# A graph transformer layer: neighbour sums three tiles ahead, in three pieces, and the neighbour mean after the softmax

## The chip, the core and the metric

The kernel runs on one core of a Trainium2 chip. The metric is device time in microseconds (us) of one execution. The kernel before took 1333.48 us, the median of three runs (1330.27 to 1333.85). One more execution was profiled: 1331.33 us, of which 1329.6 lie between its first and its last instruction (the span).

The engines are TensorE (PE in the rows; its weight loads are PEld), VectorE (DVE), ScalarE (ACT), GpSimd (POOL) and SyncE (SP, which here only issues DMAs). TensorE's granted clock varies under the throttle; in the profiled execution its mean was 0.81 of full speed.

## What is computed

1250 nodes with 512 features, some 21,000 directed edges sorted by target (each node has an edge to itself). Three branches, cut to what matters:

```python
xn = layernorm(x)
# graph branch: mean over the neighbours of the normalised rows
h = layernorm(xn) * gamma + beta
summed = segment_sum(h[src], dst); cnt = segment_sum(ones, dst)
gnn = relu(summed / maximum(cnt, 1) @ W_l.T + b_l + h @ W_r.T) + xn
# linear attention, 16 heads: q, k = relu(...), v
vk = einsum('bnhc,bnhd->bhcd', [v, 1], k); o = einsum('bnhd,bhcd->bnhc', q, vk)
mix = (o[..., :-1] / (o[..., -1:] + EPS)) @ proj.T + bias
x1 = x + gnn + mix
# product-key experts: 8 heads, two halves of 128, 256 keys each, best 16 of each half
y = layernorm(x1)
q = layernorm(y @ Wq.T + bq) * g + b                # per head, 256 wide
s0, s1 = l2norm(q0) @ l2norm(keys0).T, l2norm(q1) @ l2norm(keys1).T
sc0, ix0 = top_k(s0, 16); sc1, ix1 = top_k(s1, 16)
fs, pos = top_k(all 256 sums sc0 + sc1, 16); fi = (ix0 + ix1)[pos]
w = softmax(fs)
out = x1 + sum over heads and k of gelu(y . down[fi]) * w * up[fi]
```

## The kernel before

The nodes are worked on in ten tiles of 125 rows (T), and the five engines each have their own program, tied together by semaphores.

**Stage 1** (to about 240 us) normalises every tile, makes the five 512 x 512 products and stores W_l times h to DRAM as three bf16 planes side by side (`planes`, 1536 values to a row). It also closes the linear attention's sums. The loads stand at the head of SyncE's program (lines 241 to 252): tile 0 of x, the targets of the edges (`dst_rows`), two weights, tile 1 of x, three weights, the rest. A **prologue** (to about 470 us) then sets up the keys and weights, makes the graph sums of tiles 0 and 1 and the first queries. After it come ten **iterations** i = 0 to 9, in which several tiles are in work: p = i-1, i, n = i+1, n2 = i+2, n3 = i+3. The order of the instructions on each engine is written out by hand, in a function `iteration` for each engine.

**The graph sum of a tile.** A tile's edges come in groups of GC = 6 chunks of 128 edges, three groups to a tile in this graph. For each chunk VectorE makes a one-hot matrix edge by target (`onehots`, line 810, into the ring `D1` with RING = 3 groups), GpSimd fetches the rows of the sources with an indirect DMA into `rows` (`gather_group`, line 365), and TensorE multiplies the one into the other (`gathered_sum`, line 1166): a product of one column for the degree of the node (line 1181, into bank 5 of PSUM) and three of 512 columns for the three planes (line 1184, into bank 7). `rows` holds one group only: chunk u of the next group is fetched when chunk u of the last is summed. Of the three groups of n2, `gather_first` fetches the first at the end of the iteration before, `gather_rest` the others early in the iteration, behind the `stats` of the first two head pairs of n. After the sum come `denominators` (line 1199, attention's divisors, also in bank 5) and, after VectorE's answer, `project` (line 1191).

**An iteration on each engine.**

- TensorE (line 1333): the expert weights of p (`expert_weights`, line 1297: 126 products of 16 columns from one-hots that VectorE made), the graph sum and the denominators of n2, then `body` for n (line 1270): for each of four head pairs j it transposes the queries, makes the scores against the keys (`scores`, line 1246) and the squared norms of the queries (`query_norms`, line 1255), and makes later queries; in between stand the output of p, the projection of n2 (`project`) and the inner products of n with the experts' down rows. Behind the body stand y of n2, the transposed weights of i (bank 7) and the head queries of n2.
- ScalarE: copies the sum out of PSUM (`sums_out`, line 507, with the denominators and the degree), the projection (`projection_out`), the scores (line 553), squares the queries, applies the affine step (line 569), the experts' gelu, the softmax's exponentials and spreads the codes from which VectorE makes one-hots (`spread_codes`).
- VectorE (line 1052): `onehots(n2)`, then sorts the scores of the heads 1 to 7 of i (`sort_scores`, lines 896 to 908: two rounds of best 8, positions, replacement), with `apply_weights(p)` after head 4 and, after head 5, `add_neighbours(n2)` (line 824, which begins with the largest of degree and 1, line 826, and a reciprocal) and `attend(n2)` (line 838, the quotient of attention, with a reciprocal in line 841). Then `pair_and_weigh` (line 921): the sums of pairs, their sort, in it `sum_up(n2)` (line 845) and `norm_x1(n2)` (line 877), the search for the indices (line 957), the softmax (line 976), the first sort of n, and the one-hots of the experts of i (to line 1003).
- GpSimd (line 438): `stats(n, j)` turns the variance of head pair j into inverse deviations, `squares(n, j)` (line 401) squares the queries for the norms, `gather_first` and `gather_rest`, `index_sums` (line 410, the sums of the pair indices of i), `inverse_deviation` of y (line 388), `inverse_norms`.
- SyncE loads the kept rows of a tile (R, x and q) when VectorE is done with those of the tile before.

## Time and profile before

| | before |
|---|---|
| median of three runs | 1333.48 us (1330.27 to 1333.85) |
| the profiled execution | 1331.33 us |
| its span | 1329.6 us |
| TensorE's mean granted clock | 0.81 |
| PE busy | 978.3 us, 74% of the span |
| DVE busy | 799.1 us, 60% |
| POOL busy | 411.0 us, 31% |
| ACT busy | 318.9 us, 24% |
| moved by DMA | 109.41 MB, 82 GB/s over the span |

How to read it: the busy shares are means over stages with different limits. To 240 us TensorE is nearly always busy; in the prologue every engine waits much; the ten iterations, from about 470 us on, take some 100 us each until the last two, which have less to do. An engine's idle time costs something only where the work that ends last waits for it. In the rows below an instruction stands with its start, its duration, its engine, its line, what it writes and reads, and in square brackets how long the engine had been idle and what ended that.

### The profile page before, as it was taken

The page shows a single profiled execution, that of the slowest core. Times are in us where ns is not written, and L with a number is a line of the kernel's source. Part 1 is how long each engine was busy: PE and PEld are TensorE (multiplying, and loading weights), DVE is VectorE, ACT ScalarE, POOL GpSimd, SP SyncE. Part 2 cuts the span into 40 slices and gives each one's busy share as a digit, 9 for nine tenths or more (in the row PEclk, how much of TensorE's full clock was granted, in tenths as well). Part 3 has the DMA queues.
Part 4 walks back from the last instruction along what each step waited for, and adds up shares of the span by engine and source line. Part 5 has one row for each costly group of instructions (what it writes and reads, how often), then busy time and mean ns, then how long its engine had stood idle before and what let it go on. Part 6 is the DMA issues. An engine that isn't in the chain of part 4 may idle for free.

```text
span 1329.6 us, 16260 instructions
## 1 busy us (share of the span) xinstructions
PE 978.3 (74%) x4692; PEld 601.6 (45%) x4723; DVE 799.1 (60%) x2684; ACT 318.9 (24%) x627; POOL 411.0 (31%) x482
## 2 busy tenths in 40 slices
PE   3899999445596786875895884974974974979525
PEld 1466566112262562552571571561552652557404
DVE  2533331236291691992892893793794794689992
ACT  1111211000141420430530530530520420434220
POOL 3121120344215343343343253253153253232100
PEclk9899999677787867977966967977977977878566
DMA  6511111854204024124024024123113213100000
GB/s 216 150 68 62 51 61 65 306 184 147 94 1 143 24 72 142 32 72 142 31 72 142 31 72 139 34 72 121 52 58 115 72 44 119 60 1 8 1 8 8
DMA packets 29903, 109.41 MB, mean 82 GB/s; under 512 B 3956, under 2 KB 7400, under 8 KB 28432
## 3 DMA queue, kind: packets, MB, share of 16 engines
q0 software_dynamic: 14400, 70.79, 16.6%
q1 hardware_dynamic: 14491, 37.18, 8.6%
q10 hardware_dynamic: 948, 0.79, 0.2%
q8 instruction: 17, 0.28, 0.1%
q14 instruction: 47, 0.38, 0.1%
HBM read 94.65 MB, written 14.08 MB: 82 GB/s over the span
## 4 chain that ended last, share of the span: by engine, by line
PE 36%; DVE 24%; issue 17%; DMA 8%; ACT 6%; POOL 5%; DVEq 2%; POOLq 1%; SPq 0%; ACTq 0%
PE ps L1093 9%; DMA arena<-planes,islot 7%; PE ps L1184 6%; PE ps L1211 5%; DVE arena L901 3%; DVE side L900 3%; DVE side L896 3%; DVE side L905 3%; POOL arena L371 2%; PE ps L1246 2%; PE ps L1118 2%; ACT arena L569 2%; DVE side L908 2%; PE ps L1311 2%; PE ps L1255 2%
## 5 line engine op out<-in xcount | busy, mean ns | idle before, releaser
L371 POOL DMA_INDIRECT arena<-planes,islot x180 | 196.6, 1092 | 179.8 <-PE ps L1184 123.2
L1184 PE MATMUL ps<-arena 128*128 128x512 bf16 x510 | 171.5, 474 | 5.1 <-issue 4.5
L1211 PE MATMUL ps<-wbig,xnT 128*125 128x512 f32 x320 | 157.2, 637 | 4.7 <-ACT xnT L522 4.7
L1303 PE MATMUL ps<-arena 128*128 128x16 f16 x1260 | 118.5, 243 | 27.0 <-issue 19.3
L826 DVE TENSOR_SCALAR cnt<-arena 125x1 f32<-125x1 f32 x10 | 1.5, 153 | 221.9 <-ACT arena L512 221.9
L1303 PEld LDWEIGHTS ps<-arena 128*128 128x128 f16 x1260 | 118.1, 232 | 32.1 <-issue 23.9
L1181 PE MATMUL ps<-onesb,arena 128*128 128x1 bf16 x180 | 33.3, 185 | 107.4 <-DMA arena<-planes,islot 94.5
L1181 PEld LDWEIGHTS ps<-onesb,arena 128*128 x180 | 19.4, 108 | 184.7 <-issue 182.0
L1246 PE MATMUL ps<-knT,side 128*125 128x256 f32 x320 | 92.1, 439 | 13.2 <-ACT side L543 13.2
L1211 PEld LDWEIGHTS ps<-wbig,xnT 128*125 128x125 f32 x320 | 63.3, 204 | 80.5 <-issue 76.8
L510 ACT ACTIVATE arena<-ps 125x512 f32<-125x512 f32 x10 | 6.0, 597 | 359.2 <-PE ps L1188 359.2
L404 POOL TENSOR_TENSOR side<-side 128x500 f32<-128x500 f32 x40 | 53.6, 1341 | 116.8 <-ACT side L543 116.8
L1255 PE MATMUL ps<-ones,side 128*125 128x1 f32 x320 | 50.9, 280 | 50.7 <-POOL side L404 50.7
L1246 PEld LDWEIGHTS ps<-knT,side 128*125 128x125 f32 x320 | 67.6, 217 | 33.5 <-issue 15.2
L328 POOL TENSOR_TENSOR rs<-rs,minus_half 125x2 f32<-125x2 f32 (+1 forms) x60 | 40.7, 678 | 134.8 <-DVE rs L688 112.9
L1255 PEld LDWEIGHTS ps<-ones,side 128*125 128x125 f32 x320 | 54.2, 246 | 57.8 <-POOL side L404 50.5
L1093 PE MATMUL ps<-wbig,xnT 128*125 128x512 f32 x160 | 73.0, 601 | 0.0
L896 DVE MAX8 side<-arena 125x8 f32<-125x256 f32 x160 | 59.4, 413 | 20.6 <-ACT arena L553 20.3
L1184 PEld LDWEIGHTS ps<-arena 128*128 x540 | 47.3, 112 | 47.7 <-issue 32.5
L553 ACT ACTIVATE arena<-ps 125x512 f32<-125x512 f32 x80 | 46.9, 596 | 87.9 <-PE ps L1246 87.9
L900 DVE FIND_INDEX8 side<-side,arena 125x8 uint32<-125x256 f32 x160 | 67.1, 419 | 0.0
L901 DVE MATCH_REPLACE8 arena<-side,arena 125x256 f32<-125x256 f32 x160 | 65.6, 410 | 0.0
(217 smaller groups left out, 1750.2 us busy)
## 6 DMA issues: line engine op xcount, KB each, us to landing
wbig<-in_w_first SPq DMA_DIRECT2D x5, 1024.0 KB, 19.2
wbig<-in_w_ffn SPq DMA_DIRECT2D x5, 1024.0 KB, 13.5
planes<-arena SPq DMA_DIRECT2D x10, 375.0 KB
arena<-planes,islot POOLq DMA_INDIRECT x180, 4.5
R_kept<-arena SPq DMA_DIRECT2D x10, 250.0 KB
x_kept<-arena SPq DMA_DIRECT2D x10, 250.0 KB
q_kept<-arena SPq DMA_DIRECT2D x10, 250.0 KB
arena<-q_kept SPq DMA_DIRECT2D x10, 250.0 KB, 2.7
```

The lines of the kernel that those rows point to most:

```text
L371: nc.gpsimd.indirect_dma_start(rows[:, u, :], None, planes[:, :], bass.IndirectOffsetOnAxis(ap=islot[:, s, u:u + 1], axis=0)).then_inc(row ...
L404: nc.gpsimd.tensor_tensor(v2, vT, vT, ALU.mult).then_inc(v2_ready, 1)
L896: k = [done(nc.vector.max(v[:, 0:8], x)) for x, v, p in pairs]
L900: nc.vector.max_index(p[:, 0:8], v[:, 0:8], x)
L901: k2.append(done(nc.vector.match_replace(x, v[:, 0:8], x, LOWEST)))
L1093: last = nc.tensor.matmul(ps[0:T, bank, :], lhs[:, k, :], w[:, k, :], start=(k == 0), stop=(k == KC - 1))
L1181: nc.tensor.matmul(degree, d_ap, onesb[:, 0:1], start=False, stop=False, skip_group_check=True)
L1184: last = nc.tensor.matmul(ps[:, 7, :], d_ap, rows[:, u, D * j:D * j + D], start=False, stop=False, skip_group_check=True)
L1211: nc.tensor.matmul(ps[0:T, j % 2, :], yT[:, k, :], WqT[:, j, k, :], start=(k == 0), stop=False)
L1246: last = nc.tensor.matmul(ps[0:T, 3 + h, NK * f:NK * f + NK], vT[:, f, h, :], knT[:, f, :], start=True, stop=True)
L1255: last = nc.tensor.matmul(norms[:, c:c + 1], v2[:, f, h, :], ones[:, :], start=True, stop=True)
L1303: last = nc.tensor.matmul(ps[:, 5 + q // 32, 16 * (q % 32):16 * (q % 32) + 16], Lh_flat[:, q::64], Hh[:, part, :, :, q].rearrange("p q a - ...
```

## The change

The iterations get two more indices in place of n3: m = i+3 and m2 = i+4. The graph sums are made for tile m (the prologue makes those of tiles 0, 1 and 2), in three pieces inside `body(n)`: `sum_first(m)` after the first scores, `sum_second(m)` after the second query norms, `sum_rest(m)` after the third query norms. The denominators of m follow the last scores. `project(n2)` moves to the place behind the expert weights.

In PSUM the degree moves to a column of bank 6, the bank of the query norms: `open_columns` zeroes the last 24 columns of it, and norms and degree then add to them. The output, the inner products and the transposed weights move from bank 7 to bank 5, the projection and the denominators from bank 5 to bank 7. The last of the 126 products of the expert weights is 8 columns wide in place of 16, so that it leaves the zeroed columns alone.

GpSimd fetches the second group of m (`gather_second`) after `stats(n, 2)`, `index_sums(i)` moves behind `inverse_deviation(n2)`, the third group (`gather_rest`) follows it, ahead of `squares(n, 2)`, and the first group of m2 is fetched last. ScalarE starts an iteration with `projection_out(n2)` in place of `sums_out`, spreads the codes in one go after the third normalisation, has the gelu earlier, and copies the sum, now with a copy of the degree of its own, after `affine(n, 3)`, the denominators after the last scores. An activation of one column is added at ScalarE's start.

VectorE makes the one-hots of m, applies the experts' weights after head 3, has `sum_up(n2)` after the sorts, where it waits for the output of p (the kept x1 rows are in it), `norm_x1(n2)` ahead of the pair sorts, and `add_neighbours(m)` and `attend(m)` between the softmax and the first sort of n. SyncE loads tiles 0 and 1 of x as 112 and 13 rows each, and `dst_rows` behind the five weights. In the prologue the centring of the queries' weights is split in two halves.

```diff
@@ SyncE
-            sp.dma_start(xs[:, 0, :], x[0:T, :]).then_inc(x0_loaded, 16)
-            sp.dma_start(dst_f, dst_rows.rearrange("c (h t) -> c h t", h=2)).then_inc(edges_loaded, 16)
+            for a, b in ((0, 112), (112, T)):
+                sp.dma_start(xs[a:b, 0, :], x[a:b, :]).then_inc(x0_loaded, 16)
...
@@ GpSimd
-            def iteration(i, p, n, n2, n3):
+            def iteration(i, p, n, n2, m, m2):
                 if n is not None:
                     stats(n, 0)
                     stats(n, 1)
-                if n2 is not None:
-                    gather_rest(n2)
...
                 if n is not None:
                     squares(n, 0)
                     stats(n, 2)
+                if m is not None:
+                    gather_second(m)
+                if n is not None:
                     squares(n, 1)
-                if p is not None:
-                    index_sums(i)
-                if n is not None:
                     stats(n, 3)
                 if n2 is not None:
                     inverse_deviation(n2)
+                if p is not None:
+                    index_sums(i)
+                if m is not None:
+                    gather_rest(m)
                 if n is not None:
                     squares(n, 2)
                     squares(n, 3)
                     inverse_norms(n)
-                if n3 is not None:
-                    gather_first(n3)
+                if m2 is not None:
+                    gather_first(m2)
@@ ScalarE
             def sums_out(m):
                 act.wait_ge(agg_ready, m + 1)
                 act.wait_ge(x1_ready, m + 1)
-                nc.scalar.activation(gnn, ps[0:T, 7, :], ACT.Copy).then_inc(agg_out, 1)
+                nc.scalar.activation(gnn, ps[0:T, 7, :], ACT.Copy)
+                nc.scalar.activation(cnt[:, 0:1], degree, ACT.Copy).then_inc(agg_out, 1)
...
@@ def scores(n, cur, p, m)
-                affine(n, 3)
-                activate(n, p)
                 if p is not None:
                     exponentials(cur)
+                affine(n, 3)
+                if m is not None:
+                    sums_out(m)
                 scores_out(n, 3, cur)
+                if m is not None:
+                    denominators_out(m)
...
@@ VectorE
@@ def pair_and_weigh(i, n, n2, ahead)
                         b[:, :, 0:w].unsqueeze(2).to_broadcast([T, H, m, w]), ALU.add))
                 need(k)
+                if n2 is not None:
+                    norm_x1(n2)
...
-                if n2 is not None:
-                    sum_up(n2, need, done)
...
                 nc.vector.tensor_tensor(fs, fs, esum[:, :].unsqueeze(2).to_broadcast([T, H, TK]),
                                         ALU.mult).then_inc(w_ready, 1)
+                if ahead is not None:
+                    add_neighbours(ahead, need, done)
+                    attend(ahead, need, done)
                 if n is not None:
                     sort_scores(n, 0)
                     norms_out(n)
...
-            def iteration(i, p, n, n2, n3):
-                if n2 is not None:
-                    onehots(n2)
+            def iteration(i, p, n, n2, m, m2):
+                if m is not None:
+                    onehots(m)
                 for h in range(1, H):
                     if p is not None:
                         sort_scores(i, h)
-                    if p is not None and h == 4:
+                    if p is not None and h == 3:
                         apply_weights(p)
-                    if n2 is not None and h == 5:
-                        add_neighbours(n2, need, done)
-                        attend(n2, need, done)
-                pair_and_weigh(i, n, n2)
+                if n2 is not None:
+                    if p is not None:
+                        dve.wait_ge(out_ps, p + 1)
+                    sum_up(n2, need, done)
+                pair_and_weigh(i, n, n2, m)
@@ TensorE
+            def add_group(k):
+                pe.wait_ge(onehots_ready, k + 1)
+                for u in range(GC):
+                    pe.wait_ge(rows_loaded[u], k * 16 + 16)
...
+            def sum_first(m):
                 pe.wait_ge(mean_out, m + 1)
                 pe.wait_ge(agg_out, m + 1)
                 pe.wait_ge(proj_out, m + 1)
                 nc.tensor.matmul(ps[:, 7, :], zero16[0:1, 0:E], zero16[0:1, :], start=True, stop=False)
+                add_group(pe.value_load(bounds[0:1, 2, ds(m, 1)], min_val=0, max_val=GROUPS_MAX * NT))
+
+            def sum_second(m):
+                add_group(pe.value_load(bounds[0:1, 2, ds(m, 1)], min_val=0, max_val=GROUPS_MAX * NT) + 1)
+
+            def sum_rest(m):
...
+                with pe.Fori(2, groups) as n:
+                    add_group(before + n)
...
             def denominators(m):
                 pe.wait_ge(q_loaded, m * 16 + 16)
+                pe.wait_ge(agg_out, m + 2)
...
             def body(n, cur, p, m):
                 transpose_queries(n, 0)
                 queries(n, 2)
                 scores(n, 0)
...
+                open_columns()
+                if m is not None:
+                    sum_first(m)
                 query_norms(n, 0)
                 transpose_queries(n, 1)
-                if n2 is not None:
-                    pe.wait_ge(agg_out, n2 + 2)
                 if p is not None:
                     output(p)
                 queries(n, 3)
                 scores(n, 1)
                 query_norms(n, 1)
+                if m is not None:
+                    sum_second(m)
                 transpose_queries(n, 2)
-                if n2 is not None:
-                    project(n2)
                 inner(n, cur, p)
                 scores(n, 2)
                 query_norms(n, 2)
+                if m is not None:
+                    sum_rest(m)
                 transpose_queries(n, 3)
                 scores(n, 3)
+                if m is not None:
+                    denominators(m)
                 query_norms(n, 3)
...
-            def iteration(i, p, n, n2, n3):
+            def iteration(i, p, n, n2, m, m2):
+                pe.wait_ge(nvar_ready, i + 1)
                 if p is not None:
-                    pe.wait_ge(nvar_ready, i + 1)
                     expert_weights(p)
                 if n2 is not None:
...
-                    gathered_sum(n2)
-                    denominators(n2)
+                    project(n2)
                 if n is not None:
-                    body(n, i, p, n2)
+                    body(n, i, p, m)
```

## Rows read from the trace of the kernel before

**Rows 1.** Windows: stretch, us; busy PE, PEld, DVE, ACT, POOL; PE clock, DMA share, GB/s

```profile
680.90:782.40 101.50, 77.42 (x383) 48.24 (x385) 69.64 (x248) 28.57 (x56) 37.55 (x42) 0.78 0.25 80
1087.00:1188.00 101.00, 76.11 (x385) 47.09 (x387) 68.99 (x248) 27.06 (x56) 36.84 (x42) 0.80 0.23 73
```

**Rows 2.** List of waits: engine, what waits <- who ended it: us, number, longest

```profile
DVE cnt L826 <- ACT arena L512: 221.9, 9, 28.2
```

**Rows 3.** Timeline of VectorE in a tile: start, us, what

```profile
733.99 0.15 DVE L826 TENSOR_SCALAR cnt<-arena 125x1 f32<-125x1 f32 x1 [26.77 <-ACT arena L512]
...
736.67 3.27 DVE L841 RECIPROCAL arena<-arena 128x500 f32<-128x500 f32 x1
...
761.63 3.56 DVE L957 TENSOR_TENSOR arena<-arena,side 125x3200 int16<-125x3200 int16 x2
...
774.28 0.75 DVE L896 MAX8 side<-arena 125x8 f32<-125x256 f32 x2
...
784.83 0.68 DVE L1003 TENSOR_TENSOR arena<-arena,side 128x1024 f16<-128x1024 f16 x1
```

**Rows 4.** Timeline of TensorE in the same tile

```profile
685.39 11.80 PE L1303 MATMUL ps<-arena 128*128 128x16 f16 x126
...
703.66 0.58 PE L1170 MATMUL ps<-zero 1*128 1x512 f16 x1 [6.47 <-DVE hT L1015]
...
705.67 0.18 PE L1181 MATMUL ps<-onesb,arena 128*128 128x1 bf16 x1 [1.43 <-issue]
...
711.71 0.17 PE L1181 MATMUL ps<-onesb,arena 128*128 128x1 bf16 x1
...
733.16 0.59 PE L1235 MATMUL ps<-ident,arena 125*128 125x125 f32 x4
...
749.91 0.93 PE L1255 MATMUL ps<-ones,side 128*125 128x1 f32 x8
...
751.16 3.60 PE L1195 MATMUL ps<-projT,xnT 128*125 128x512 f32 x8
...
766.12 1.84 PE L1255 MATMUL ps<-ones,side 128*125 128x1 f32 x8 [6.07 <-POOL side L404]
...
770.08 3.77 PE L1246 MATMUL ps<-knT,side 128*125 128x256 f32 x8 [1.18 <-ACT side L543]
```

**Rows 5.** Timeline of GpSimd in the same tile

```profile
681.65 2.80 POOL L371 DMA_INDIRECT arena<-planes,islot  x1 [0.95 <-POOL islot L366]
...
695.01 0.19 POOL L366 COPY islot<-arena 128x6 uint32 x1 [1.28 <-issue]
...
720.25 0.97 POOL L371 DMA_INDIRECT arena<-planes,islot  x1 [0.96 <-PE ps L1184]
721.52 0.94 POOL L371 DMA_INDIRECT arena<-planes,islot  x1 [0.30 <-issue]
...
748.54 2.11 POOL L416 TENSOR_TENSOR side<-side 125x128 f32<-125x128 f32 x7 [5.81 <-DVE side L923]
751.93 0.71 POOL L328 TENSOR_TENSOR rs<-rs,minus_half 125x2 f32<-125x2 f32 x1
...
763.84 2.24 POOL L404 TENSOR_TENSOR side<-side 128x500 f32<-128x500 f32 x1
```

**Rows 6.** Windows: a stretch in the middle of the expert weights of one tile

```profile
1199.00:1203.00 4.00, 4.00 (x46) 4.00 (x46) 4.00 (x18) 0.00 (x0) 0.00 (x0) 0.50 0.00 0
```

**Rows 7.** Timeline of TensorE in the prologue and in iteration 0

```profile
359.05 1.07 PE L1235 MATMUL ps<-ident,arena 125*128 125x125 f32 x4 [15.06 <-issue]
...
398.62 0.39 PE L1170 MATMUL ps<-zero 1*128 1x512 f16 x1
...
427.73 1.16 PE L1202 MATMUL ps<-arena 128*128 128x125 f32 x8
```

**Rows 8.** Timeline of VectorE at the start

```profile
13.91 0.69 DVE L683 BATCH_NORM_STATS2 bn<-arena 125x6 f32<-125x512 f32 x1 [13.78 <-DMA arena<-in_x]
```

**Rows 9.** Windows: one microsecond in which rows of a tile of 125 are loaded

```profile
1050.00:1051.00 1.00, 1.00 (x4) 0.49 (x3) 1.00 (x7) 0.06 (x1) 0.00 (x0) 1.00 0.33 129
```

More of the change, by code:

```diff
@@ L473, in _ @@
             act.dma_start(bqf, bq.rearrange("(h e) -> h e", h=H)).then_inc(bq_loaded, 16)
+            act.wait_ge(consts_ready, 1)
+            nc.scalar.activation(cnt[0:T, 0:1], ones[0:T, :], ACT.Identity)
             act.wait_ge(small_loaded, 16 * 3)
@@ L1038, in prologue @@
                 means_of_weights()
-                center_weights((0, 1, 2, 3))
-                norm_x1(0, True)
+                center_weights((0, 1))
                 add_neighbours(1, need, done)
                 attend(1, need, done)
+                norm_x1(0, True)
+                onehots(2)
                 sum_up(1, need, done)
+                clear_steps(count[0])
+                count[0] = 0
+                center_weights((2, 3))
+                add_neighbours(2, need, done)
+                attend(2, need, done)
                 sort_scores(0, 0)
@@ L1162, in _, with open_columns @@
             last.then_inc(mixed_ps, 1)
-            degree = ps[:, 5, 4 * T:4 * T + 1]
-            def gathered_sum(m):
+            def open_columns():
+                nc.tensor.matmul(ps[:, 6, 488:512], zero16[0:1, 0:E], zero16[0:1, 0:24], start=True, stop=False,
+                                 skip_group_check=True)
+            def add_group(k):
+                pe.wait_ge(onehots_ready, k + 1)
+                for u in range(GC):
+                    pe.wait_ge(rows_loaded[u], k * 16 + 16)
+                    d_ap = D1[:, ds(k % RING, 1), u, :].rearrange("p a n -> p (a n)")
+                    nc.tensor.matmul(ps[:, 6, 488:489], d_ap, onesb[:, 0:1], start=False, stop=False,
+                                     skip_group_check=True)
+                    for j in range(3):
+                        last = nc.tensor.matmul(ps[:, 7, :], d_ap, rows[:, u, D * j:D * j + D], start=False,
+                                                stop=False, skip_group_check=True)
+                    last.then_inc(slots_free, 1)
+            def sum_first(m):
                 pe.wait_ge(mean_out, m + 1)
@@ L1194, in project @@
                 for g in range(4):
-                    last = nc.tensor.matmul(ps[0:T, 5, :], pin[:, g, :], projT[:, g, :], start=(g == 0),
+                    last = nc.tensor.matmul(ps[0:T, 7, :], pin[:, g, :], projT[:, g, :], start=(g == 0),
                                             stop=(g == 3))
@@ L1254, in query_norms @@
                         c = H * f + 2 * j + h
-                        last = nc.tensor.matmul(norms[:, c:c + 1], v2[:, f, h, :], ones[:, :], start=True,
-                                                stop=True)
+                        last = nc.tensor.matmul(norms[:, c:c + 1], v2[:, f, h, :], ones[:, :], start=False,
+                                                stop=True, skip_group_check=True)
                 last.then_inc(nrm_ps, 1)
@@ L1316, in prologue @@
                 pe.wait_ge(mixed_ready, 1)
-                gathered_sum(0)
-                denominators(0)
-                project(0)
-                gathered_sum(1)
-                denominators(1)
-                pe.wait_ge(bq_ready, 48)
+                for m in range(3):
+                    open_columns()
+                    sum_first(m)
+                    sum_second(m)
+                    sum_rest(m)
+                    denominators(m)
+                    if m == 1:
+                        pe.wait_ge(bq_ready, 48)
+                        pe.wait_ge(up_loaded, 16)
+                    if m < 2:
+                        project(m)
                 pe.wait_ge(Wq_centered, 1)
-                pe.wait_ge(up_loaded, 16)
                 transpose_y(0)
                 head(0)
-                project(1)
-                pe.wait_ge(agg_out, 3)
+                pe.wait_ge(Wq_centered, 2)
                 body(0, None, None, None)
```

141 lines of the change are left out of this document (62 added, 79 removed).

## The prediction, made before the changed kernel was run

> **What bounds the kernel now.** I read the busy times by stretch first, then the list of waits, then one tile on each engine. The ten tiles after the prologue set the time: seven stretches like the two in [rows 1], from softmax to softmax, take some 101.5 us each. In such a tile neither large engine is full: in the first of the two VectorE works 69.64 of 101.5 us and TensorE 77.42. The list of waits names the gap: VectorE stands 221.9 us in nine waits, the longest 28.2, before the neighbour count, line 826 [rows 2]. In the shown tile this is one stall of 26.77 us [rows 3]. TensorE's rows tell what it waits for: from 703.66 to 733.16 [rows 4] TensorE does nothing but the graph sum and the denominators of tile i+2, and most of that is waiting for gathered rows. The row buffer is single, so group 2 is fetched only when group 1 is summed. VectorE needs the result before it can go on with head 5, so the stall stands in the middle of the tile's chain. A second, smaller wait will matter: TensorE stands 6.07 us before the third pair of query norms, until GpSimd has squared the queries [rows 4].
>
> **The tile after the change.** The sums now belong to tile i+3 and lie in three pieces inside the body of tile i+1; VectorE asks for them only after the softmax. The 26.77 goes, and the question is which chain is late next. I follow the new order from the end of the one-hots round to the end of the next one-hots; the path leaves one engine for another where the program's waits say so.
>
> 1. Expert weights, 11.8 [rows 4]: 11.8.
> 2. The projection, moved to here: 3.6 [rows 4], and 2.0 for the clock. Expert weights run with a granted clock of 0.50 of 2.4 GHz, the lower level, though TensorE is busy all the time [rows 6], so what follows starts there; bounds 0 and 3.6 (all at half clock). 17.4.
> 3. From the first transposes to the second scores the order is as before: 733.16 to 749.91, 16.75 [rows 4], among it the output. 34.15.
> 4. In this stretch the first piece is put. Two register loads cost a gap of 1.43 and six chunks ran from 705.67 on at 1.21 each, near half clock [rows 4]; one load, the zeroing and six chunks at full clock: 5.3. Its rows were fetched in the tile before. 39.45.
> 5. ScalarE's score copies and squares, then GpSimd's deviation: 749.91 [rows 4] to 752.64 [rows 5], 2.7. 42.2.
> 6. GpSimd's queue is now: inverse deviation 0.7 (by the 0.71 for two columns), index sums 2.11, register loads 1.28, index copy 0.19 and a gap of 0.96, six gathers at 0.95 + 0.30 = 7.5, and only then the third squares [rows 5]. Beside VectorE's 16-bit comparisons a gather took 2.80 and the squares 2.24 [rows 5]; in the new order the last three gathers meet such work, so I add 2.5 (bounds 0 and 5.5) and take 2.1 for the squares (bounds 1.0 and 2.24). 59.5.
> 7. TensorE waits for these squares, some 9 us after its third scores, loses its clock as it did at 766.12, and does norms 1.84, two loads 1.4, the third piece 6.0 (3.7 at full clock, 7.3 at half), the closing product 0.4. 69.1.
> 8. Last transposes, ScalarE's affine step and last scores: 767.96 to 773.85 at half clock [rows 4]; 4.8 taken, 3.5 at full clock. Denominators 1.6 (1.16 at full clock [rows 7]), their copy 0.83 (733.16 to 733.99, [rows 3, 4]). 76.3. ScalarE's copy of the sum and the new copy of the count lie beside the last scores; count and mean lie there too, so they cost nothing unless the scores come early.
> 9. VectorE's reciprocal 3.27 [rows 3] and product: 4.0. 80.3.
> 10. First sort of the next tile to last one-hot: 774.28 to 785.51, 11.2 [rows 3]. 91.5.
> 11. Some fifteen hand-overs between engines, estimated at 0.1: 93.
>
> So 8.5 less than 101.5, for six tiles (iterations 1 to 6): 51 us. All small ends together give 84.5, all large ones 101. On this chain VectorE still waits some 9 us for the sum, after its softmax, and 4 us each for the output (sum_up now waits for it) and for the inverse deviation. What queues behind those waits is the sorting of the next heads: TensorE's expert weights wait for the one-hots, and their old cover, the head queries, ends some 6 us sooner. The six gathers of the second piece keep GpSimd from the second squares, but TensorE needs those only after output, queries and scores, some 3 us later than they come. SyncE's loads of tile i+4 start after attend, as before, with most of a tile to land. The one-hots are three tiles ahead now; their ring is free, as the sums before them ended in the body.
>
> A rule may change step 6. The row shows a gather's issue stretched to 2.80 beside line 999, a tensor_tensor. The Trainium skill, page SBUF — State Buffer, section Who interferes with whom, says that a tensor_tensor takes only the shared read interface, and infers that the writing of DMA descriptors is not held up by it. By that rule 2.5 falls out of each tile; the row speaks against it, and I go with the row.
>
> **Iteration 7** has no sums any more. From the softmax of iteration 6 to the expert weights 30 us remain of the chain (93 less 63); then 34.75 to the second scores (steps 1 to 3 and a zeroing of 0.6), 3.4 to the inverse deviation, and 18 for VectorE's pair sorts to softmax, of which the last 12.6 stand in [rows 3]. 86 in place of 101.5: 15.5 less. Iterations 8 and 9 had no sums before either: no change.
>
> **Prologue.** A third sum is done ahead, 398.62 to 428.89, 30.3 [rows 7], and the same stretch falls out of iteration 0. Its cover: before 359.05 TensorE stood 15.06 [rows 7] until GpSimd had fetched and normalised. So +15, less 30.3, and 3 for the pieces in iteration 0's body: 12 less (bounds: nothing hidden, +3; all hidden, 27 less).
>
> **Start.** VectorE's first work waits 13.78 for the first 125 rows of x [rows 8]. Loads of 125 rows move 129 GB/s with a third of the DMA engines busy [rows 9]. Splitting into 112 and 13 rows, and putting dst_rows behind the weights, should bring them earlier: 0 at least (another load may hold it, or the weights come late next), 9 at most (two thirds of the 13.78, if three times as many engines shorten all of it), 7 taken, with a table load of ScalarE that the added activation moves ahead. The rule behind it: the Trainium skill, page DMA: Bandwidth & Descriptors, section Why a DMA increments its semaphore by 16 and not by 1, has a DMA take the largest number of engines up to 16 that divides its outer dimension, 5 for 125 rows and 16 for 112; the third in [rows 9] agrees.
>
> **Sum**, against the profiled execution (1331.33, span 1329.6; the median, 1333.48, is 0.16% above): 1331.3 - 51 - 15.5 - 12 - 7 = 1246.
>
> **Rivals.**
> A, slower: GpSimd's issue becomes the bound. If the twelve gathers of pieces two and three take 2.80 + 0.30 each as in the first row of [rows 5], the second piece lands 9 later than TensorE asks for it, and step 6 grows by 8.6 more: 17.7 a tile, 1246 + 6 x 17.7 = 1352. It decides from 15 a tile (1336), an issue pitch of 2.85. Against it: beside VectorE's sorts gathers took 1.25, as in [rows 5]. 6%.
> B, the stall only moves: VectorE waits as long after the softmax as it did before head 5, and a tile stays at 101.5; then 1331.3 - 15.5 - 12 - 7 = 1297. For it: steps 2, 6, 7 and 8 all at their large ends. 13%.
> C, VectorE becomes the bound: TensorE keeps its clock and the squares are not late; a tile at some 80, its 69.64 of work and short waits: 1246 - 78 = 1168. Against it: the 6.07 wait stands in the old tile too. 8%.
> D, gathers are not stretched by VectorE: 90.5 a tile, 1231. 15%. This is the SBUF page's rule as a mechanism.
>
> **How the numbers follow.** Forecast 1246 with its own spread of 1225 to 1275: 55%; A 6, B 13, C 8, D 15, and 3 for a change that brings nothing or a cost I don't see. The range goes to 1203 and 1292: all ends of the tile but the extreme ones together, D inside, A and C and part of B outside. A difference of 0.3% is about what a measurement here can tell from none. Faster: all but A and the rest, 0.91; same 0.02; slower 0.07.
>
> **What would show it.** Right: no stall at line 826 in the middle of the sorts, a wait of about 9 for the sum after the softmax, tiles of 93, TensorE idle 7 to 9 before the third norms and about 6 before expert weights, first VectorE work at 5 to 8 us. Wrong: gather issues above 2 us in pieces two and three (A), a wait after softmax above 15 (B), VectorE's idle under 12 a tile (C).

## The result and the profile after

The changed kernel took 1198.95 us (median of 4 runs, 1198.87 to 1200.66) against 1332.53 before (4 runs): a ratio of 0.9002, with an interval of 0.8986 to 0.9018. The forecast was 1246 with a range from 1203 to 1292: the direction was right, and the gain of 133.6 was more than half as large again as the 85 forecast. The profiled execution took 1198.91, its span 1197.1.

The page's busy times after (engine, us and share of the span, instructions):

```profile
PE 941.8 (79%) x4725; PEld 587.3 (49%) x4726; DVE 787.2 (66%) x2684; ACT 318.8 (27%) x637; POOL 399.4 (33%) x482
```

The list of waits after (columns as in [rows 2]):

```profile
DVE cnt L840 <- ACT cnt L522: 123.8, 10, 37.0
...
PE ps L1337 <- issue: 53.5, 8, 8.7
...
PE ps L1285 <- POOL side L411: 43.1, 7, 6.8
DVE side L894 <- POOL x1rstd L397: 42.5, 8, 15.6
```

The work is nearly the same (TensorE's busy time fell by 36.5 at a mean granted clock of 0.84 for 0.81); most of what went is gaps. VectorE's wait for the sum has moved to line 840, behind the softmax; of its 123.8, three waits of up to 37.0 lie in the prologue. Beside it stand TensorE's two waits that the prediction looked for, for the one-hots ahead of the expert weights (line 1337, put down to issue, though the last one-hot ends 0.1 before) and for GpSimd's squares ahead of the third norms (line 1285), and VectorE's for the inverse deviation (line 894).

The tiles, from softmax to softmax (columns as in [rows 1]): iteration 1, a later one of the same kind, iteration 7 and iteration 8.

```profile
456.25:536.73 80.48, 65.71 (x369) 43.72 (x368) 67.83 (x248) 28.38 (x56) 37.22 (x42) 0.85 0.33 102
621.78:707.04 85.26, 70.24 (x385) 45.57 (x382) 68.03 (x247) 28.40 (x56) 37.58 (x42) 0.84 0.31 96
962.77:1043.45 80.68, 64.10 (x344) 43.89 (x342) 64.58 (x244) 28.79 (x58) 17.52 (x22) 0.82 0.01 4
1043.45:1104.85 61.40, 53.24 (x289) 38.40 (x288) 57.41 (x232) 24.96 (x51) 14.31 (x20) 0.78 0.02 5
```

So a tile takes 85.2 in place of 101.5 and of the forecast 93. Now one tile along the predicted chain. TensorE's timeline, in place of [rows 4]:

```profile
562.84 11.89 PE L1337 MATMUL ps<-arena 128*128 128x16 f16 x126 [6.44 <-issue]
574.58 5.24 PE L1224 MATMUL ps<-projT,xnT 128*125 128x512 f32 x8
579.66 0.59 PE L1265 MATMUL ps<-ident,arena 125*128 125x125 f32 x4
...
585.60 0.37 PE L1204 MATMUL ps<-zero 1*128 1x512 f16 x1
...
600.89 0.93 PE L1285 MATMUL ps<-ones,side 128*125 128x1 f32 x8
...
618.43 1.84 PE L1285 MATMUL ps<-ones,side 128*125 128x1 f32 x8 [6.82 <-POOL side L411]
620.32 0.18 PE L1193 MATMUL ps<-onesb,arena 128*128 128x1 bf16 x1
620.36 1.44 PE L1196 MATMUL ps<-arena 128*128 128x512 bf16 x3
...
626.23 0.81 PE L1196 MATMUL ps<-arena 128*128 128x512 bf16 x3
...
627.00 0.37 PE L1217 MATMUL ps<-zero 1*128 1x512 f16 x1
...
629.13 1.99 PE L1276 MATMUL ps<-knT,side 128*125 128x256 f32 x8 [1.18 <-ACT side L557]
630.95 1.05 PE L1232 MATMUL ps<-arena 128*128 128x125 f32 x8
```

GpSimd's in the same tile, in place of [rows 5]; the fetches are line 375, the squares line 411:

```profile
603.63 0.54 POOL L397 TENSOR_TENSOR x1rstd<-x1rstd,minus_half 125x1 f32 x1
604.14 2.03 POOL L423 TENSOR_TENSOR side<-side 125x128 f32<-125x128 f32 x7
606.12 0.19 POOL L370 COPY islot<-arena 128x6 uint32 x1
607.27 1.09 POOL L375 DMA_INDIRECT arena<-planes,islot  x1 [0.96 <-POOL islot L370]
...
612.41 1.98 POOL L375 DMA_INDIRECT arena<-planes,islot  x1 [0.30 <-issue]
614.70 1.76 POOL L375 DMA_INDIRECT arena<-planes,islot  x1 [0.30 <-issue]
616.47 1.90 POOL L411 TENSOR_TENSOR side<-side 128x500 f32<-128x500 f32 x1
```

VectorE's, with its first work of the kernel ahead, in place of [rows 3, 8]:

```profile
10.97 0.69 DVE L697 BATCH_NORM_STATS2 bn<-arena 125x6 f32<-125x512 f32 x1 [10.83 <-DMA arena<-in_x]
...
611.76 1.82 DVE L969 TENSOR_TENSOR arena<-arena,side 125x3200 int16<-125x3200 int16 x1
613.82 1.82 DVE L969 TENSOR_TENSOR arena<-arena,side 125x3200 int16<-125x3200 int16 x1 [0.24 <-ACT arena L583]
...
629.58 0.15 DVE L840 TENSOR_SCALAR cnt<-cnt 125x1 f32<-125x1 f32 x1 [7.80 <-ACT cnt L522]
...
632.76 3.28 DVE L854 RECIPROCAL arena<-arena 128x500 f32<-128x500 f32 x1 [1.20 <-ACT arena L526]
...
647.22 0.69 DVE L1016 TENSOR_TENSOR arena<-arena,side 128x1024 f16<-128x1024 f16 x1
```

The next expert weights start at 648.01. The steps of the prediction, read from these rows:

| step | from, to | predicted | measured |
|---|---|---|---|
| 1 expert weights | 562.84, 574.58 | 11.8 | 11.7 |
| 2 projection | to 579.66 | 5.6 | 5.1 |
| 3, 4 to the second scores, with the first piece | to 600.89 | 22.05 | 21.2 |
| 5 copies, deviation | to 603.63 | 2.7 | 2.7 |
| 6 GpSimd's queue and the squares | to 618.37 | 17.3 | 14.7 |
| 7 norms and third piece | to 627.37 | 9.6 | 9.0 |
| 8 last scores, denominators, copy | to 632.76 | 7.2 | 5.4 |
| 9 reciprocal, product | to 636.75 | 4.0 | 4.0 |
| 10 first sort to one-hots | to 647.91 | 11.2 | 11.2 |
| 11 hand-overs | to 648.01 | 1.5 | 0.1 |

### The profile page after: what moved, and what is told of

The parts are those of the page before. It is cut to its first block, busy times and chain, and to the rows that moved or that the text cites. A ratio compares the mean times of both kernels' runs of the same rounds, so it can differ in the third digit from the quotient of the medians.

```text
span 1197.1 us, 16318 instructions
## 1 busy us (share of the span) xinstructions
PE 941.8 (79%) x4725; PEld 587.3 (49%) x4726; DVE 787.2 (66%) x2684; ACT 318.8 (27%) x637; POOL 399.4 (33%) x482
## 4 chain that ended last, share of the span: by engine, by line
PE 62%; issue 14%; DVE 8%; POOL 7%; DMA 4%; ACT 3%; POOLq 2%; SPq 0%; DVEq 0%; ACTq 0%
PE ps L1241 11%; PE ps L1337 10%; PE ps L1113 10%; PE ps L1196 7%; PE ps L1224 5%; POOL arena L375 4%; PE ps L1276 4%; DMA arena<-planes,islot 3%; PE ps L1345 3%; PE ps L1138 3%; PE ps L1285 2%; PE ps L1265 1%; DMA arena<-in_x 1%; POOL side L411 1%; PE ps L1145 1%
## 5 line engine op out<-in xcount | busy, mean ns | idle before, releaser
L375 POOL DMA_INDIRECT arena<-planes,islot x180 | 203.3, 1129 | 105.0 <-issue 50.0
L1337 PE MATMUL ps<-arena 128*128 128x16 f16 (+1 forms) x1260 | 118.6, 243 | 61.3 <-issue 53.5
L1196 PE MATMUL ps<-arena 128*128 128x512 bf16 x540 | 159.1, 443 | 0.0
L1241 PE MATMUL ps<-wbig,xnT 128*125 128x512 f32 x320 | 150.1, 613 | 5.3 <-ACT xnT L536 5.3
L1276 PE MATMUL ps<-knT,side 128*125 128x256 f32 x320 | 80.2, 395 | 25.7 <-ACT side L557 25.7
L840 DVE TENSOR_SCALAR cnt<-cnt 125x1 f32<-125x1 f32 x10 | 1.5, 154 | 123.8 <-ACT cnt L522 123.8
L1276 PEld LDWEIGHTS ps<-knT,side 128*125 128x125 f32 x320 | 60.5, 194 | 42.1 <-ACT side L557 21.0
L557 ACT ACTIVATE side<-ps,cols 128x250 f32<-128x250 f32 x80 | 40.4, 557 | 132.1 <-PE ps L1265 132.0
L1113 PE MATMUL ps<-wbig,xnT 128*125 128x512 f32 x160 | 73.1, 601 | 0.0
L1285 PEld LDWEIGHTS ps<-ones,side 128*125 128x125 f32 x320 | 46.6, 217 | 48.2 <-POOL side L411 45.9
L913 DVE FIND_INDEX8 side<-side,arena 125x8 uint32<-125x256 f32 x160 | 67.4, 421 | 0.0
L921 DVE FIND_INDEX8 side<-side,arena 125x8 uint32<-125x256 f32 x160 | 65.4, 422 | 0.0
L1224 PE MATMUL ps<-projT,xnT 128*125 128x512 f32 x80 | 55.0, 848 | 12.2 <-DVE xnT L856 9.6
```

The costliest lines, as they stand in the source:

```text
L375: nc.gpsimd.indirect_dma_start(rows[:, u, :], None, planes[:, :], bass.IndirectOffsetOnAxis(ap=islot[:, s, u:u + 1], axis=0)).then_inc(row ...
L913: nc.vector.max_index(p[:, 0:8], v[:, 0:8], x)
L921: last = nc.vector.max_index(p[:, 8:16], v[:, 8:16], x)
L1113: last = nc.tensor.matmul(ps[0:T, bank, :], lhs[:, k, :], w[:, k, :], start=(k == 0), stop=(k == KC - 1))
L1196: last = nc.tensor.matmul(ps[:, 7, :], d_ap, rows[:, u, D * j:D * j + D], start=False, stop=False, skip_group_check=True)
L1224: last = nc.tensor.matmul(ps[0:T, 7, :], pin[:, g, :], projT[:, g, :], start=(g == 0), stop=(g == 3))
```

## The experiments

Each starts from the changed kernel (1198.95) unless it says so. The table has the time from one start of the expert weights to the next, for the six tiles with sums, and the medians.

| kernel | tiles | median us | ratio to before |
|---|---|---|---|
| before | 100.3 102.9 100.2 101.2 101.7 101.7 | 1332.53 | 1 |
| changed | 85.1 85.2 85.3 85.3 85.5 85.0 | 1198.95 | 0.9002 (0.8986 to 0.9018) |
| GpSimd 2.0 later | 86.3 85.6 85.4 85.4 87.9 85.8 | 1205.96 | 0.9054 (0.9024 to 0.9085) |
| third squares first | 85.1 85.1 84.4 86.0 85.9 87.9 | 1204.72 | 0.9064 (0.9025 to 0.9103) |
| sum in one place | 89.9 91.3 91.5 90.4 91.1 92.0 | 1241.95 | 0.9327 (0.9289 to 0.9364) |
| comparisons split | 83.4 84.8 82.7 84.6 82.6 84.5 | 1190.26 | 0.8929 (0.8904 to 0.8954) |
| mean late | 76.6 84.3 85.1 85.5 85.3 76.0 | 1183.68 | 0.8886 (0.8857 to 0.8916) |
| mean late, VectorE written out | 78.2 78.7 78.7 78.3 78.5 78.3 | 1157.00 | 0.8711 (0.8674 to 0.8747) |

**GpSimd 2.0 later.** Does the tile's chain go through GpSimd's queue?

```diff
                 if m is not None:
+                    nc.gpsimd.tensor_tensor(side[0:T, 3144:3154], ones[0:T, :].to_broadcast([T, 10]),
+                                            minus_half[0:T, 0:10], ALU.pow)
                     gather_rest(m)
```

> The changed kernel with one added GpSimd operation of ten columns (a power, written to unused columns) ahead of the third group's fetch of every tile; by the rows of powers of one, two and sixteen columns (0.54, 0.73, 2.94 us) it takes some 2.0 us. Theory (the tile's chain goes through GpSimd's queue: index sums, third fetch, third squares, then TensorE's third norms): each of the six tiles from iteration 1 on grows by 2.0, iteration 0 perhaps too, 1199 + 12 to 14 = 1211 to 1213. Rival (the wait for the squares is slack, VectorE or TensorE sets the tile): 1199 to 1201.

It took 1205.96: 7.0 more, half of the theory's and more than the rival's. GpSimd's timeline in a tile, its third squares:

```profile
707.65 1.03 POOL L411 TENSOR_TENSOR side<-side 128x500 f32<-128x500 f32 x1
```

TensorE's timeline in the same tile, the third norms:

```profile
708.73 1.84 PE L1287 MATMUL ps<-ones,side 128*125 128x1 f32 x8 [7.82 <-POOL side L411]
```

The added operation took 1.97, but TensorE's wait grew by 1.0 only: the squares now start when the VectorE instruction beside them is nearly over, and take 1.03 instead of 1.90. The third piece then took 0.6 less from the norms on, at half clock for three chunks where it had been four. So the chain does run there, but most of a delay on it is given back: the shown tile grew by 0.1. The 7.0 stand mainly before the first expert weights (2.7 later) and in the first and fifth tile (1.2 and 2.4); why there was not followed up.

**Third squares first.**

```diff
-                if m is not None:
-                    gather_rest(m)
                 if n is not None:
                     squares(n, 2)
+                if m is not None:
+                    gather_rest(m)
+                if n is not None:
                     squares(n, 3)
```

> The changed kernel with the third squares ahead of the third group's fetch on GpSimd. Theory (same chain): TensorE's wait of 6.8 before the third norms goes; the third piece is then limited by the fetch, which starts some 2.5 later (squares at about 607.4 on the changed kernel's clock, fetches issued to about 620, last rows there at about 623, summed at 624 instead of 627.0), so 3 less a tile, 1199 - 7 x 3 = 1178 (range 1172 to 1186). Rival (the rows come no earlier, the wait only moves from the squares to the rows): 1196 to 1202.

1204.72: 5.8 more; the theory's gain didn't come. The rival's picture did, though the time lies 2.7 above its range. GpSimd's timeline in a tile, ahead of its third fetch:

```profile
696.30 0.19 POOL L370 COPY islot<-arena 128x6 uint32 x1 [1.23 <-issue]
```

TensorE's, the first chunk of the third piece and the closing product:

```profile
701.68 0.17 PE L1194 MATMUL ps<-onesb,arena 128*128 128x1 bf16 x1 [2.68 <-DMA arena<-planes,islot]
...
711.97 0.37 PE L1218 MATMUL ps<-zero 1*128 1x512 f16 x1
```

TensorE waits for the rows now, 5.9 in all before five of the six chunks, where it had waited 6.82 for the squares. GpSimd's row also prices what step 6 had charged. With only the squares, of 1.02, at work ahead of them, the register loads cost another 1.23. Behind the index sums, as in the changed kernel, they cost nothing (the copy at 606.12 follows the sums from 604.14, of 2.03, at once).

**Sum in one place.** `sum_first` and `sum_second` move to `sum_rest`, and GpSimd fetches the second and third group after the third squares:

```diff
                 query_norms(n, 2)
                 if m is not None:
+                    sum_first(m)
+                    sum_second(m)
                     sum_rest(m)
```

> The changed kernel with the three pieces of the sum in one place again, after the third query norms; GpSimd fetches the second and third group after the third squares. Theory (the pieces matter because the row buffer is single): the first two pieces leave their places (-8.4), the wait for the squares goes (-6.8), and a sum of some 26 stands in place of 6.65: a tile of 85.2 - 8.4 - 6.8 + 19.4 = 89.4, so 1199 + 6 x 4.2 = 1224 (1215 to 1240). Rival (nothing is recouped, the whole sum is on the path): 85.2 - 8.4 + 19.4 = 96.2 a tile, 1265. Rival (pieces are worth nothing, only three tiles ahead and VectorE's order count): 1199.

1241.95, just above the theory's range; a tile takes some 91. The wait for the squares is gone, and the sum takes 28.4, from 618.53 to the end of its closing product, since each group is fetched only as the last one is summed (TensorE's timeline, first chunk of the third group):

```profile
639.08 0.18 PE L1193 MATMUL ps<-onesb,arena 128*128 128x1 bf16 x1 [4.45 <-DMA arena<-planes,islot]
...
646.54 0.37 PE L1217 MATMUL ps<-zero 1*128 1x512 f16 x1
```

With 28.4 for the expected 26 the theory gives 91.8. So of the 16.1 that a tile gained (101.3 to 85.2), some 6 are owed to the pieces, given the rest of the change. The other 10 belong to that rest, the longer lead and VectorE's order among it; no run takes these apart.

**Comparisons split.** VectorE's 16-bit comparisons beside which fetches were long, in smaller instructions:

```diff
-                for half in range(2):
-                    g = slice(4 * half, 4 * half + 4)
-                    dve.wait_ge(cirep_ready, i * 4 + (2 * half + 2))
+                for q in range(8):
+                    g = slice(q, q + 1)
+                    dve.wait_ge(cirep_ready, i * 4 + (q // 2 + 1))
...
-                    nc.vector.tensor_tensor(Lh[:, a, :, :], lo16[:, a, :].unsqueeze(1).to_broadcast([128, LO, 64]),
-                                            iotaL, ALU.is_equal)
+                    for b in range(0, LO, LO // 4):
+                        nc.vector.tensor_tensor(Lh[:, a, b:b + LO // 4, :],
+                                                lo16[:, a, :].unsqueeze(1).to_broadcast([128, LO // 4, 64]),
+                                                iotaL[:, b:b + LO // 4, :], ALU.is_equal)
```

> The changed kernel with VectorE's 16-bit comparisons in smaller instructions: the search for the indices in eight of one head instead of two of four, each of the two one-hot comparisons of 4096 in four of 1024. Theory (GpSimd's fetch waits until the running instruction of VectorE ends): the stretched fetches (2.76 beside the one-hots, 1.76 to 2.0 beside the search, against 0.95 alone) fall below 1.4, the third squares from 1.9 to about 1.2; 1.5 to 2 less on GpSimd's queue, 0.5 more on VectorE's one-hots, a tile 1 to 1.5 shorter: 1199 - 7 x 1.2 = 1190 (1186 to 1196). Rival (they share a path by bytes, whatever the length of an instruction): fetches as long as before and 0.5 more a tile: 1202 to 1205. Rival (the rule of the Trainium skill, page SBUF - State Buffer, section Who interferes with whom, that a tensor_tensor doesn't hold up the writing of descriptors): no fetch is stretched by VectorE, and none changes.

1190.26, as the first theory had it. GpSimd's timeline, two fetches beside the search and one beside the one-hots:

```profile
609.79 1.22 POOL L375 DMA_INDIRECT arena<-planes,islot  x1 [0.30 <-issue]
611.32 1.15 POOL L375 DMA_INDIRECT arena<-planes,islot  x1 [0.30 <-issue]
...
640.35 1.16 POOL L375 DMA_INDIRECT arena<-planes,islot  x1 [0.93 <-POOL islot L370]
```

They had been 1.98, 1.76 and 2.76. VectorE does the same work on the same bytes, so it is the length of its instruction that the fetch waits out. The changed kernel's rows agree: its two fetches, from 612.41 and 614.70, end 0.81 and 0.82 after the two comparisons (613.58 and 615.64). VectorE can be held up as well: one of the eight parts of the search took 1.92, beside GpSimd's squares, where the median was 0.57.

**Mean late.** The neighbour mean and the quotient leave the path from the sum to the one-hots:

```diff
-                if ahead is not None:
-                    add_neighbours(ahead, need, done)
-                    attend(ahead, need, done)
                 if n is not None:
                     sort_scores(n, 0)
...
                 last.then_inc(onehot3, 1)
+                if ahead is not None:
+                    add_neighbours(ahead, need, done)
+                    attend(ahead, need, done)
...
-                    if p is not None and h == 3:
+                    if p is not None and h == 2:
```

> The changed kernel with the neighbour mean and the quotient moved behind the one-hots of the experts (from between softmax and first sort), and the experts' weights applied after head 2 instead of 3, since VectorE gets there some 6 later. Theory (the path goes from the closed sum over VectorE's mean, quotient, first sort and one-hots to the expert weights, TensorE idle 6.4 ahead of them): the mean and the quotient leave the path, TensorE's idle time falls to about 1, a tile from 85.2 to about 80, 1199 - 7 x 5.3 = 1162 (1155 to 1172). Rival (VectorE, with its work now all behind the one-hots, brings the applied weights and x1 late, and TensorE waits there instead): 1190 to 1205.

1183.68: neither. The first and the last tile fell to 76.6 and 76.0, the four between them stayed. Those four begin with the turn of VectorE's loop over iterations 1 to 5, and there VectorE stood (its timeline, first work of an iteration):

```profile
651.94 2.69 DVE L832 TENSOR_TENSOR arena<-iotaN,ecol  x3 [9.60 <-issue]
```

Two kernels follow this up. In one, VectorE's loop is written out:

```diff
-            iterations(dve, prologue, iteration)
+            prologue()
+            for i in range(NT):
+                at = lambda k: k if k < NT else None
+                iteration(i, i - 1 if i else None, at(i + 1), at(i + 2), at(i + 3), at(i + 4))
```

> The kernel with the neighbour mean and the quotient behind the experts' one-hots, and VectorE's loop over iterations 1 to 5 written out as straight code; the other engines keep their loops. In the looped kernel a tile fell to 76.6 in iteration 1 and to 76.0 in the last one, but four others stayed at 84.3 to 85.5, and in those VectorE stood 9.1 to 10.1, ended by nothing that the profile shows, ahead of the neighbours' one-hots, its first work after the loop's turn. Theory (it fetches its code there, and that waits for the loads of kept rows that the quotient has just released): the stall goes and all six tiles take some 77, 1183.7 - 4 x 8.6 = 1149 (1140 to 1157). Rival (it waits for register loads or for a free slot of the ring, which stay): 1180 to 1186.

1157.00, the upper end of the theory's range: all six tiles at 78.2 to 78.7, 3.5% under the changed kernel. Written out, only 1.9 is left of the stall (the same place in VectorE's timeline):

```profile
633.21 2.69 DVE L832 TENSOR_TENSOR arena<-iotaN,ecol 128x768 f16 x3 [1.86 <-issue]
```

In the other the loop is kept, and SyncE's loads of kept rows come some 11 later:

```diff
-            def load_tile(m):
-                sp.wait_ge(pin_ready, m + 1)
+            def load_tile(m, late=False):
+                sp.wait_ge(*((proj_ready, m) if late else (pin_ready, m + 1)))
...
-                load_tile(i + 3)
+                load_tile(i + 3, True)
```

> The kernel with mean and quotient behind the experts' one-hots, VectorE's loop kept, and SyncE's loads of the next kept rows released by the projection instead of the quotient, so some 11 later and behind the loop's turn. Theory (the fetch of VectorE's code waits behind these loads in the DMA engines): the stall of 9 to 10 falls to 3 or less, 1183.7 - 4 x 7 = 1156 (1145 to 1165). Rival (GpSimd's fetches alone fill the DMA engines, or no DMA is concerned): the stall stays, 1180 to 1186.

1170.18 (0.8786, 0.8764 to 0.8808), between the two forecasts. The same place again:

```profile
641.90 2.69 DVE L832 TENSOR_TENSOR arena<-iotaN,ecol  x3 [6.28 <-issue]
```

The stall fell to 6.3 to 7.0, so the loads make about a third of it. What makes the rest was not tried; that GpSimd's fetches, which run there too, lengthen it is a guess.

**Five more.** The changed kernel with VectorE's loop written out and nothing else:

> The changed kernel, nothing moved, with VectorE's loop over iterations 1 to 5 written out as straight code. Theory (its stall at the loop's turn is 0.6 to 1.8 and lies beside the expert weights, off the path): 1195 to 1200. Rival (code at the turn costs here too): 1190 or less.

1196.85 (0.8994, 0.8973 to 0.9015): no difference beyond the intervals, so in the changed kernel the turn costs little or nothing.

Mean late, written out, and the comparisons split:

> The same as the kernel with mean and quotient late and VectorE's loop written out, with VectorE's 16-bit comparisons in smaller instructions besides. Theory (GpSimd's fetch of the third group is still on the tile's chain): another 1 to 1.5 a tile, 1141 if the other takes 1149. Rival (TensorE, busy some 75 of 77, or VectorE is the bound now): no gain, or 0.5 a tile more for the extra instructions.

1155.00 (0.8675, 0.8656 to 0.8695) against 1157.00, five of six tiles at 77.8 to 78.5: no clear gain, as the rival has it. What the split gives on GpSimd's queue no longer sets the tile; whether TensorE or VectorE does was not tested.

Mean late and third squares first, with the loop:

> The changed kernel with two edits: the third squares ahead of the third group's fetch, and the neighbour mean and quotient behind the experts' one-hots (weights applied after head 2). Theory (both lie on one chain and add up): 85.2 - 3 - 5.3 = 77 a tile, 1199 - 7 x 8.3 = 1141, unless TensorE's own work (some 77 a tile) stops it at about 1150. Rival (one takes the other's cover, the better of the two alone decides): 1162.

1186.56 (0.8908, 0.8882 to 0.8935), no better than mean late alone, and the stall at the loop's turn is in it (9.0 to 9.2). It tells nothing on the sum of the two.

SyncE's first loads as before (tiles 0 and 1 whole, the edges' targets behind tile 0):

> The changed kernel with SyncE's first loads as before: tiles 0 and 1 of x as 125 rows each, the targets of the edges behind tile 0. ScalarE's early activation stays. Theory: the first rows come 2.94 later, and the 1.28 of the table load stays saved, so 1199 + 2.6 to 3 = 1202. Rival (the loads are worth the 7 of the prediction): 1206. Rival (what the start gained came from the table load alone): 1199.

1201.85 (0.9013, 0.8995 to 0.9031). The medians differ by 2.9, as the theory said, but the intervals overlap; the traces decide. VectorE's timeline, its first work:

```profile
13.94 0.69 DVE L695 BATCH_NORM_STATS2 bn<-arena 125x6 f32<-125x512 f32 x1 [13.81 <-DMA arena<-in_x]
```

ScalarE's timeline, its table load, which stays ahead here:

```profile
3.30 1.28 ACT L483 ACT_TABLE_LOAD   x1 [3.30 <-issue]
```

TensorE's first product with a weight starts at 22.41 here, at 19.43 in the changed kernel and at 23.68 before: 3.0 for the loads and 1.3 for the table load.

GpSimd's index sums of iteration 8 earlier:

```diff
+                early = p is not None and n is not None and n2 is None
...
+                if early:
+                    index_sums(i)
                 if n is not None:
                     stats(n, 3)
```

> The changed kernel with GpSimd's index sums of iteration 8 ahead of the last inverse deviations of the queries, as in the kernel before; all other iterations as they are. Theory (iteration 8 got 3.35 longer because VectorE waits 1.64 and 0.95 for the spread codes, which ScalarE has only after the later index sums): 1199 - 2.6 = 1196.4. Rival (it is not the index sums but ScalarE's order of the spreads): 1199.

1199.45 (0.9001, 0.8981 to 0.9022): nothing that can be measured; by the traces iteration 8 took 60.4 and not 61.4. The index sums started 40.6 behind the softmax of iteration 7 (1044.59 here) where it had been 46.0 (GpSimd's timeline):

```profile
1085.19 1.98 POOL L423 TENSOR_TENSOR side<-side 125x128 f32<-125x128 f32 x7 [4.59 <-DVE side L940]
```

The spreads started 46.9 behind it where it had been 47.9 (ScalarE's timeline):

```profile
1091.51 5.81 ACT L587 ACTIVATE arena<-side 125x1600 int16<-125x1600 f32 x4
```

So 1.0 is the index sums'. For the rest the trace speaks for the rival: the change put all four spreads behind ScalarE's third normalisation, and there they wait in its queue. No run moved them back.

## Why the prediction was wrong

**What was right.** The stall at line 826 left the middle of the sorts; VectorE waits 7.8 behind the softmax (forecast about 9), TensorE 6.44 before the expert weights (about 6) and 6.82 before the third norms (7 to 9). The chain runs through the engines in the order of the steps, and the mean-late kernel, written out, shows that its end (steps 8 to 10) sets the tile: taking mean and quotient off it gave 6.8 a tile.

**What failed: the sizes, in steps 6, 8 and 11.** The tile was put at 93 and took 85.2. A third of the miss, 2.6, is step 6: the register loads cost nothing where enough work is queued ahead of them (1.28 charged; the squares-first kernel shows 1.23 where there is less), the stretched fetches cost 2.0 and not 2.5, and the other items were each 0.1 to 0.3 high. Step 8 gave 1.8: the transposes, the last scores and the denominators ran at full clock (1.99 for the scores against 3.77 in [rows 4]), since full clock had come back in the third piece's last two chunks (0.81 against 1.44); up to the scores they took 3.75 where 4.8 had been taken, the denominators 0.9 where it was 1.6. Step 11 gave 1.4: the hand-overs were already inside the rows from start to start, so they were counted twice. Steps 2, 4 and 7 gave 0.5 to 0.9 each. In step 7 register loads were again charged for nothing: 1.4, while the third piece (620.32) follows the norms at once. All errors of the tile lay on one side. "All small ends together", 84.5, was nearly the tile that came, and the range treated it as an extreme. It was also added up wrongly: the bounds given in steps 2, 6, 7 and 8 make 83.4 and 100.1, not 84.5 and 101.

**The count of the tiles** was the second miss. The six tiles of the sum were taken at the same price, but from softmax to softmax the first of them took 80.5: its first part lies in iteration 0, which has no expert weights, so the sum closed at 457.37, 1.1 after the softmax (5.6 in the shown tile), and the one-hots followed after 21.5, not 26. The six gained 102.7 (609.5 to 506.8) in place of 51.

**The smaller terms.** Iteration 7 gained 20.6 (15.5 forecast), by the same shorter steps. Prologue and iteration 0 gained 9.4 (12). The start gained 3.8 (7), counted at the first graph sum: VectorE's first work came 2.9 sooner and not at 5 to 8, and the table load gave 1.3; the changed part of the 13.78 was about a fifth, and the value taken lay near the end that shortens all of it. Iterations 8 and 9, forecast unchanged, lost 4.4, 3.4 of it in iteration 8, where VectorE waits for the spreads; ScalarE's new order was costed at nothing though it stands on the path where no sum covers it. Together 102.7 + 20.6 + 9.4 + 3.8 - 4.4 + 0.3 (the end) = 132.4, the difference of the two profiled executions. The shortfalls at the prologue, the start and iterations 8 and 9 took 10.2 off the miss, which is luck.

**The rivals.** A did not come: in the shown tile the third piece's fetches took 1.5 a step (607.27 to 616.46), and it decides from 2.85. B did not: the wait behind the softmax is 7.8, not 27. Nor did C: VectorE still idles 17.2 of the 85.3 in the shown stretch, and the squares are late. D was wrong as a mechanism: the fetches are stretched, by 2.0 in the third piece, and the split removes most of it. The Trainium skill, page SBUF — State Buffer, section Who interferes with whom, infers that a tensor_tensor does not hold up the writing of DMA descriptors. This case disagrees for these instructions: a fetch took 2.76 beside a whole one and 1.16 beside a split one.

## What to carry to other kernels

Where a forecast sums many small steps of one chain, check that each duration is not already inside the gap between two starts, and do not call the sum of all small ends an extreme: one cause, work queued ahead of the step or a clock that is back, moves several of them together. Price the first tile of a pipeline apart from the rest, since it starts out of an iteration with less work. And after a stall is removed, look which part of the new path needs the awaited result at once: here the sorts and one-hots did not, and moving the mean behind them was worth 6.8 a tile more.

## What the runs showed that was not expected

VectorE stood 9.1 to 10.1 at the turn of a loop of one tile's code, with nothing in the profile that it waited for, when the turn came just after the loads of three kept blocks of 250 KB had been released; 6.3 to 7.0 with those loads later, 1.9 in straight code, and 0.6 to 1.8 at the same turn in the changed kernel, where the loads had been released some 11 earlier. The trace shows code coming in meanwhile: in each of these stalls two packets ran on a DMA queue that the profile calls instruction. Here is that queue in the mean-late kernel, 642.3 to 652, around the stall shown above (packets, MB, share of 16 engines):

```profile
q14 instruction: 2, 0.02, 0.5%
```

They started at 643.86 and 649.41; with the loads later, at 636.67 and 639.48. So 2.7 of the 3.3 that the later loads saved in the shown stall lie between the two packets. In straight code no such packet runs at that place. The trace doesn't name the engine whose code a packet carries, so that it is VectorE's is read from these times.

The Trainium skill, page Runtime: NRT & Kernel Launch, section Instruction fetch mechanics, says that a taken branch out of the pages held makes the engine fetch its code by DMA before it goes on. The runs agree: the stall goes with the loop (9.6 to 1.9) and shrinks with the transfers beside it (to 6.3).

A fetch on GpSimd waits out the VectorE instruction beside it, here of the kind that compares 16-bit values from two inputs: 2.76 beside one of 2.29, 1.16 when that one was cut in four.
